# Attention with a causal mask copied into PSUM by ScalarE in place of a mask matmul

**Trace summary.** How to read it: one execution, slowest core, us unless ns; L and a number is a source line. 1 busy time by engine, 2 the same in 40 slices (tenths; PEclk the granted TensorE clock), 3 DMA queues, 4 the chain that set the end, 5 groups by cost and what they waited for, 6 DMA issues and landing times.

```text
span 359.6 us, 6363 instructions
## 1 busy us (share of the span) xinstructions
PE 316.7 (88%) x2256; PEld 247.4 (69%) x2271; DVE 248.6 (69%) x594; ACT 159.9 (44%) x273; POOL 169.5 (47%) x244
## 2 busy tenths in 40 slices
PE   6988319999999999987999899899999989989970
PEld 3973117667676676665788788787878778878760
DVE  4656405877877778727647767778978876777884
ACT  2660005555456554666544445445254344544510
POOL 4940315345455553484441734428447172441842
PEclk9996757999999999999999999999999999999995
DMA  7979980213033030000000000000000100000000
GB/s 207 305 122 293 343 161 11 57 38 93 4 89 75 21 90 5 1 6 2 1 2 0 2 0 0 2 1 2 29 1 2 31 2 0 2 0 0 2 30 29
DMA packets 19837, 18.52 MB, mean 52 GB/s; under 512 B 2414, under 2 KB 16658, under 8 KB 19742
## 3 DMA queue, kind: packets, MB, share of 16 engines
q1 hardware_dynamic: 19372, 17.92, 19.0%
q10 hardware_dynamic: 434, 0.20, 0.2%
HBM read 10.51 MB, written 7.60 MB: 50 GB/s over the span
## 4 chain that ended last, share of the span: by engine, by line
PE 50%; DVE 18%; POOL 10%; DMA 9%; issue 6%; SPq 3%; ACT 2%; POOLq 0%; ACTq 0%; DVEq 0%
PE banks L1170 13%; PE banks L1204 7%; PE banks L1101 6%; POOL silu_w L547 5%; DMA qk_rows<-qk_parts 5%; PE banks L1128 4%; PE banks L1110 3%; PE banks L1099 3%; DMA q_st<-m_rows 3%; SPq L396 3%; DVE hid_w L936 3%; DVE y_out L965 3%; POOL hid_sum L539 3%; POOL rms_inv L526 2%; PE banks L1114 2%
## 5 line engine op out<-in xcount | busy, mean ns | idle before, releaser
L1170 PE MATMUL banks<-f_hi,up_gate 128*128 128x512 f32 x256 | 94.7, 404 | 0.0
L757 DVE TENSOR_REDUCE m_neg<-banks 128x2 f32<-128x512 f32 (+1 forms) x96 | 64.9, 688 | 37.7 <-PE banks L1101 36.8
L547 POOL TENSOR_TENSOR silu_w<-silu,wb_sb 128x512 f32<-128x512 f32 x48 | 61.8, 1294 | 32.6 <-ACT silu L679 32.6
L593 ACT ACTIVATE probs<-banks 128x1024 f32<-128x1024 f32 x64 | 48.4, 808 | 45.3 <-PE banks L1110 45.3
L1204 PEld LDWEIGHTS banks<-down_w,hid_w 128*128 128x128 f32 x384 | 49.6, 191 | 8.1 <-DVE hid_w L936 4.7
L1170 PEld LDWEIGHTS banks<-f_hi,up_gate 128*128 128x128 f32 x256 | 48.4, 189 | 8.5 <-issue 0.2
L1204 PE MATMUL banks<-down_w,hid_w 128*128 128x128 f32 x384 | 51.4, 277 | 1.5 <-DVE hid_w L936 1.0
L936 DVE SCALAR_TENSOR_TENSOR hid_w<-banks,b_cols,silu_w 128x512 f32<-128x512 f32 x48 | 35.8, 746 | 21.6 <-POOL silu_w L547 12.5
L679 ACT ACTIVATE silu<-banks,gate_b 128x512 f32<-128x512 f32 x64 | 44.1, 689 | 14.3 <-PE banks L1170 11.2
L1170 PE MATMUL banks<-f_lo,up_gate 128*128 128x512 f32 x128 | 50.3, 393 | 0.0
L1101 PE MATMUL banks<-k_st,q_st 104*128 104x512 f32 x96 | 48.9, 548 | 1.4 <-issue 1.4
(11 more groups left out here) (166 smaller groups left out, 514.7 us busy)
## 6 DMA issues: line engine op xcount, KB each, us to landing
q_st<-qk_rows SPq DMA_DIRECT2D x32, 96.0 KB
k_st<-qk_rows SPq DMA_DIRECT2D x32, 96.0 KB
qk_rows<-qk_parts SPq DMA_DIRECT2D x2, 1024.0 KB, 7.5
x_sb<-in_L_attn_x_dram SPq DMA_DIRECT2D x4, 256.0 KB, 4.5
qk_rows<-qk_parts SPq DMA_DIRECT2D x4, 256.0 KB, 8.3
qk_rows<-xb_sb SPq DMA_DIRECT2D x1, 1024.0 KB, 12.0
qk_rows<-x SPq DMA_DIRECT2D x1, 1024.0 KB, 11.3
out_dram<-xb_sb SPq DMA_DIRECT2D x4, 256.0 KB, 2.2
```

What stands on the lines that cost most here:

```text
L547: pool.tensor_tensor(silu_w[e % 2][:], silu[e % 2][:], wb_sb[e % 2][:], ALU.mult).then_inc(silu_w_done, 1)
L593: act.activation(probs[r][:, lo:lo + w], bank, ACT.Exp).then_inc(exp_done, 1)
L757: dve.tensor_reduce(dst, max_bank[k % 2].rearrange("p (h k) -> p h k", h=heads), AX.X, ALU.max, negate=True).then_inc(max_done, 1)
L1170: last = pe.matmul(bank, w, f[q][:], start=(k == 0), stop=(k == 2))
```

**Old kernel.**

| | before |
|---|---|
| median of 3 runs | 362.08 us (360.7 to 363.6) |
| the profiled execution's own time | 361.27 us |
| its span | 359.6 us |
| TensorE matmuls busy | 316.7 us (88%) |
| TensorE weight loads busy | 247.4 us (69%) |
| VectorE busy | 248.6 us (69%) |
| ScalarE busy | 159.9 us (44%) |
| GpSimd busy | 169.5 us (47%) |

**Reference program.**

```python
q = (x @ Wq + bq).reshape(b, s, H, HD).transpose(0, 2, 1, 3)
k = (x @ Wk).reshape(b, s, H, HD).transpose(0, 2, 1, 3)
v = (x @ Wv).reshape(b, s, H, HD).transpose(0, 2, 1, 3)
scores = jnp.einsum('bhqd,bhkd->bhqk', q, k) / jnp.sqrt(jnp.float32(HD))
scores = scores - slopes[None, :, None, None] * positions[None, None, None, :]
scores = jnp.where(causal[None, None, :, :], scores, FORESIGHT)
attn = jax.nn.softmax(scores, axis=-1)
out = jnp.einsum('bhqk,bhkd->bhqd', attn, v)
x = _layernorm(x + out.transpose(0, 2, 1, 3).reshape(b, s, H * HD) @ Wo + bo)
x = _layernorm(x + ffn(x))
```

**Change tried.** In the eight second-tile pieces of a batch (k = 1, 2, 4, 5, 7, 8, 10, 11), ScalarE copies the mask from SBUF into the last 128 keys of both heads in the bank, once the reduction of the piece before in the same bank is done. TensorE waits for that copy, writes the scores of the first 128 keys with one matmul (start and stop) and adds those of the last 128 keys to the mask with another. First-tile pieces keep their mask matmul. ScalarE's copies for batch b + 1 stand between its exponentials and copies of batch b; those of batch 0 stand ahead of the first copy of maxima.

```diff
--- before.py
+++ after.py
@@ -222,6 +222,7 @@
         rows_out = [sem(f"rows_out{g}") for g in range(NG)]
         st_in = [sem(f"st_in{p}") for p in range(NST)]
         s_done = sem("s_done")
+        mask_set = sem("mask_set")
         max_done = sem("max_done")
         m_hi = sem("m_hi")
         m_lo = sem("m_lo")
@@ -592,6 +593,13 @@
                         wait_from_1(act, av_done, n - 1)
                     act.activation(probs[r][:, lo:lo + w], bank, ACT.Exp).then_inc(exp_done, 1)
 
+            def mask(b, *ks):
+
+                for k in ks if b < B else ():
+                    wait(act, max_done, NBANK * b + k - 1)
+                    act.copy(max_bank[k % 2].rearrange("p (h k) -> p h k", h=2)[:, :, P:S],
+                             causal[:].rearrange("p (o d) -> p o d", o=1).broadcast_to((P, 2, P))).then_inc(mask_set, 1)
+
             def copy_av(b, p, u):
                 n = 4 * b + u
                 wait_from_1(act, av_done, n + 1)
@@ -617,16 +625,22 @@
 
                 if not first:
                     copy_av(b - 1, 1 - p, 3)
+                mask(b + 1, 1, 2)
                 exps(4 * b, 0)
+                mask(b + 1, 4)
                 exps(4 * b + 1, 1)
+                mask(b + 1, 5)
                 copy_av(b, p, 0)
+                mask(b + 1, 7)
                 exps(4 * b + 2, 0)
+                mask(b + 1, 8)
                 if not first:
                     copy_onT(b - 1)
                 if last:
                     act.wait_ge(xin_ready, 1)
                     high_part(0, 0)
                 copy_av(b, p, 1)
+                mask(b + 1, 10, 11)
                 exps(4 * b + 3, 1)
                 if not last:
                     copy_m(b + 1)
@@ -650,6 +664,9 @@
                 act.copy(gate_hi[:, 4 * half:4 * half + 4, :].rearrange("p n i -> p (n i)"), banks[:, 5 + half, :]).then_inc(fw_hi, 1)
 
 
+            act.wait_ge(causal_loaded, 16)
+            act.wait_ge(xlo_done, NG)
+            mask(0, 1, 2, 4, 5, 7, 8, 10, 11)
             copy_m(0)
             for b in range(B):
                 batch(b, b % 2, b == 0, b == B - 1)
@@ -1096,9 +1113,14 @@
                     first, heads, width, q0 = HU * u, HU, P, 0
                 else:
                     first, heads, width, q0 = HU * u + 2 * (part - 1), 2, S, P
-                pe.matmul(bank.rearrange("p (h k) -> p h k", h=heads)[:, :, width - P:width], ident_bf[:], causal_bf[:, 0:heads, :],
-                          start=True, stop=False, skip_group_check=True)
-                pe.matmul(bank.rearrange("p (h k) -> p h k", h=heads), q_st[p][0:ROWS_MAX, u, q0:q0 + P], k_st[p][0:ROWS_MAX, first:first + heads, 0:width],
+                out = bank.rearrange("p (h k) -> p h k", h=heads)
+                q = q_st[p][0:ROWS_MAX, u, q0:q0 + P]
+                if part == 0:
+                    pe.matmul(out, ident_bf[:], causal_bf[:, 0:heads, :], start=True, stop=False, skip_group_check=True)
+                else:
+                    pe.wait_ge(mask_set, 2 * U * b + 2 * u + part)
+                    pe.matmul(out[:, :, 0:P], q, k_st[p][0:ROWS_MAX, first:first + heads, 0:P], start=True, stop=True, skip_group_check=True)
+                pe.matmul(out[:, :, width - P:width], q, k_st[p][0:ROWS_MAX, first:first + heads, width - P:width],
                           start=False, stop=True, skip_group_check=True).then_inc(s_done, 1)
 
             def scores_for_exp(b, u):
```

**Forecast.** The prediction took TensorE to bound steady attention. To 362.1 us it added 38.9 us for seven batches (5.55 us each, waits net of saving) and 1.5 us for batch 0, giving 402 us, range 391 to 414.

**Outcome.** Change in run time: +12.6%.

| | before | after |
|---|---|---|
| median | 362.14 us (360.7 to 363.6) | 411.29 us (405.02 to 422.02, 4 runs) |
| ratio to before, with its 95% interval | | 1.126 (1.119 to 1.133) |
| profiled execution: time, span | 361.27 us, 359.6 us | 422.02 us, 420.3 us |
| mean granted TensorE clock of it | 0.955 | 0.883 |
| TensorE matmuls busy | 316.7 us (88%) | 342.0 us (81%) |

The ratio is taken over the runs with the least disturbed clock, so it stands for 408 us and not for the median of all four. The four runs of the changed kernel differ in the clock: 405.0, 409.3, 413.3 and 422.0 us at mean granted clocks of 0.935, 0.919, 0.907 and 0.883. The trace is that of the slowest.

The account below looks back on a forecast made before the run.

Parts of the forecast that it names:

- TensorE bounds attention before the change, and ScalarE has room for the copies: Steady attention, one batch of 14.50 us: TensorE busy 14.10 us, ScalarE 8.04 us, rising to 11.0 us with the mask copies.
- A mask copy costs what ScalarE's copy of the attention product costs, 0.37 us: On ScalarE, each mask copy of 256 elements should cost about 0.37 us; the range allows for 0.30 to 0.45 us.
- The waits by piece: TensorE waiting for masks: pieces 1 and 2 about 0.8 us, 4 1.0, 5 1.6, 8 1.25, 7 0.3, 10 0.7.
- 5.55 us a batch net of the saving: Sum of TensorE's waits for masks less its saved work, per attention batch; over seven batches 38.9 us.
- The change gives back 0.96 us of TensorE work a batch: Eight second-tile pieces a batch each save 0.12 us on TensorE: two halves take 0.24 us in place of 0.36.
- The 0.48 us for four products of 256 columns: Four 256-column products on TensorE take about 0.48 us, so the two halves of a score matmul should take about 0.24 us.
- The masks of the first batch add an estimated 1.5 us at the start: Mask copies of batch 0, standing between its reductions, add an estimated 1.5 us.
- The eighth batch and the feed-forward part keep their time: The last attention batch and the feed-forward part after it were to take as long as before.
- The clock: TensorE's clock may fall in the new gaps; allowed for in the range, with no size given.
- The strongest way to a faster time, masks ready ahead of TensorE, 355 us: Attention: no waits for masks, only 0.96 us a batch saved in seven batches, 355 us; faster by over 1%: chance 0.04.

**Why the kernel became slower, and where the prediction was right or wrong.**

**The main cause is the place of the mask copies in ScalarE's queue.** A batch's row maxima come from 12 pieces of scores, numbered 0 to 11, and eight of them (1, 2, 4, 5, 7, 8, 10, 11) now wait for a mask that ScalarE copies. That copy stands in ScalarE's queue behind exponentials or a copy which TensorE has only just fed, so the two engines take turns. In the trace after the change TensorE stands idle 40.1 us until a mask copy ends, up to 1.6 us a time. With five of the eight masks moved one step earlier in ScalarE's queue, and nothing else altered, the kernel took 372.7 us in place of 411.3. With the same copies made at the same places but read by nobody, and the old mask matmul kept, it took 362.5 us against 362.2 before. So neither the copies nor ScalarE's load is the cause; the wait for them is. At full clock the waits cost 38.9 us: with them filled by small matmuls, so that the clock stayed up, the kernel took 401.1 us. The other 10.2 us of the loss, in the median, are TensorE's clock, which falls to half with these waits.

Point by point:

- *TensorE bounds attention before the change, and ScalarE has room for the copies.* Right. The kernel whose copies nobody reads had ScalarE at 10.45 us a batch (forecast: 11.0) and the same batch of 14.50 us.
- *A mask copy costs what ScalarE's copy of the attention product costs, 0.37 us.* Right: 0.384 us in the mean.
- *The waits by piece.* Right in place and nearly in size: 0.8 us was forecast for pieces 1 and 2 together, then 1.0, 1.6, 1.25 and 0.7 us for pieces 4, 5, 8 and 10, each net of the saving; the idle times in the trace are 0.86 us at piece 1, then 1.11, 1.58, 1.29 and 0.86 us. Piece 7 was to wait 0.3 us; with the gaps filled and the clock full it waited 0.31. The six waits make 6.0 us a batch.
- *5.55 us a batch net of the saving.* Close at full clock, and in part by luck: with the waits filled with small matmuls a batch took 20.19 us, 5.7 us over the 14.49 before, but two errors cancel in the 5.55, as the next point shows.
- *The change gives back 0.96 us of TensorE work a batch.* Wrong, by a factor of three. With the masks of the eight pieces left out altogether, and so no waits for them either, a batch took 14.15 to 14.19 us, only 0.30 to 0.35 us less, and the kernel 360.9 us, 1.3 us less than before. The full saving, 0.23 us a piece in place of 0.36, was there in two pieces of the eight and half of it in a third. The other five together took 1.92 us against 1.91 before: the mask matmul was gone, but the 0.19 us weight load of the first half no longer ran under other work. The pitch of work back to back was taken for every piece. The 0.48 us for four products of 256 columns, from which it was worked out, is not in the row cited, which shows 0.72 us from the first start to the last end; half of it, 0.24 us, is nevertheless what the two best pieces took. The waits before the saving come to 20.19 - 14.17 = 6.0 us, where 5.55 + 0.96 = 6.5 us had been summed, so a saving 0.6 us too large stood against waits 0.5 us too long.
- *The masks of the first batch add an estimated 1.5 us at the start.* About right, as far as single traces show: the first exponential starts at 55.06 us against 53.92. In the three kernels in which TensorE waits for masks it starts at 54.5 to 55.6 us, in the three others at 53.0 to 54.1.
- *The eighth batch and the feed-forward part keep their time.* Right: from the last copy of the maxima to the end the traces show 206.9 us before and after.
- *The clock.* Named only as a reason for the range, and no term of the sum; that is the step that was missing from the 402 us. In six of seven batches the granted clock fell from full to half during a wait of 1.6 us or at most 1.1 us behind it, and twice more right behind a wait of 1.3 us and 2.6 us behind one of 0.9; one batch took 25.10 us at a mean clock of 0.67, its neighbour 21.55 at 0.92. With the gaps filled the kernel took 401.1 us, 1 us from the forecast of 402, which left the clock out; unfilled it took 411.3 us in the median and anything from 405 to 422. So the range of 391 to 414 held the median by little, and one of the four runs lies outside it.
- *The strongest way to a faster time, masks ready ahead of TensorE, 355 us.* It did not come about, and it was out of reach: even with no mask in the eight pieces the kernel took 360.9 us.

Put together: 362.1 us before, minus about 1 us of saving, plus about 40 us of waits at full clock, plus about 10 us of clock give the 411.3 us measured.

What stays open: how much of the 10.5 us that the kernel with the earlier masks still loses (372.7 against 362.2) could be had back by another order. Its trace shows 9.8 us of waits for masks, with 0.86 us a batch at piece 1, whose mask was not moved, and 3.7 us of waits for exponentials, against 0.8 before the change. The share of the clock is the less sharp of the two: the changed kernel itself ran from 405.0 to 422.0 us.

**What to carry to other kernels.**

Before work is moved to an engine with free time, put its instructions into that engine's queue, in order, and ask for each one what stands in front of it and who feeds that: a copy of 0.4 us behind exponentials that the waiting engine has only just fed costs that engine 1 to 1.6 us, and busy shares (44% here) say nothing of it. Place a producer right behind the event that frees its buffer, not behind the consumer's previous product. Add a term for the clock where TensorE gets long gaps: here the batches whose waits were 0.9 us and less kept a clock of 1.00, and those with waits of up to 1.6 us did not. Take the pitch of back-to-back matmuls as a saving only where the weight load of the first one runs under other work.

**What the runs showed that was not expected.**

- A gap of 1.5 us with no TensorE work was followed by half the clock (1.00 to 0.50 between 106 and 108 us of the trace), but the length of a gap did not settle it: the clock was already at half 0.2 us into another gap of that length, fell behind a gap of 1.27 us and stayed at 1.00 behind one of 1.29. How long it stayed at half differed from batch to batch of one trace, some 3 us in one and over 15 us in the next. From run to run the mean clock was 0.883 to 0.935, and the time 422 to 405 us.
- More matmuls made the kernel faster: 28 small ones a batch, in the gaps, took 10.2 us off.
- The same copy by ScalarE took 382 ns into PSUM in the changed kernel and 407 ns into SBUF in the one that copied into a scratch tile (medians of 64). The Trainium skill ("ScalarE: Activation LUTs", "Step-by-step: what each stage is for") says that ScalarE writes PSUM with less latency than SBUF; these two numbers agree.
